# A mixture of experts on chosen tokens: gather and scatter by TensorE, sums by tokens

**Profiler page.** The page is one execution under the profiler, slowest core; times in us unless marked ns, Lnnn a source line. Parts: engine busy times, 40 slices in busy tenths (PEclk is TensorE's granted clock), DMA queues, the critical chain, the costliest instruction groups (busy, mean ns, idle before and its releaser), DMA issues.

```text
span 542.3 us, 12038 instructions
## 1 busy us (share of the span) xinstructions
PE 507.7 (94%) x4553; PEld 336.4 (62%) x4568; DVE 369.8 (68%) x813; ACT 228.3 (42%) x507; POOL 154.5 (28%) x261
## 2 busy tenths in 40 slices
PE   8999899989988999998799999999999888899996
PEld 3677576546864447876376666666665546666662
DVE  6887366745744978886256676767676586578886
ACT  1436643123563005676644333333332224756551
POOL 4455411025633016886201010101010241012110
PEclk9999999999999989998879999999999998999999
DMA  8960014320000000001002424242422010122411
GB/s 286 304 128 15 12 60 148 131 62 2 4 2 1 1 1 4 4 4 40 3 0 63 137 68 134 69 135 68 135 88 97 20 40 1 42 78 77 156 48 50
DMA packets 31268, 36.87 MB, mean 68 GB/s; under 512 B 2408, under 2 KB 25712, under 8 KB 31216
## 3 DMA queue, kind: packets, MB, share of 16 engines
q1 hardware_dynamic: 30048, 34.58, 21.1%
q10 hardware_dynamic: 1168, 1.58, 0.9%
HBM read 35.50 MB, written 0.66 MB: 67 GB/s over the span
## 4 chain that ended last, share of the span: by engine, by line
PE 75%; DVE 8%; issue 6%; POOL 6%; ACT 3%; DMA 2%; SPq 0%; POOLq 0%; DVEq 0%; ACTq 0%
PE psum L569 72%; DVE x_tok L1786 2%; DMA wT<-in_projections 1%; POOL rstd_slot L1398 1%; DVE x_norm L1520 1%; POOL rstd L1348 1%; PE psum L702 1%; POOL w_up_lo L1412 1%; POOL shift_slot L1400 1%; POOL x_tok L1383 1%; DVE hid L1640 0%; DVE stats L1510 0%; PE psum L782 0%; POOL rstd L1459 0%; POOL rstd_rms L1464 0%
## 5 line engine op out<-in xcount | busy, mean ns | idle before, releaser
L569 PE MATMUL psum<-xT_hi,w_up_lo 128*128 128x512 f32 x224 | 127.7, 570 | 3.5 <-ACT over L1218 1.9
L569 PE MATMUL psum<-hid,w_dn 128*128 128x512 f32 x224 | 112.3, 594 | 1.6 <-DVE hid L1662 0.7
L1412 POOL TENSOR_TENSOR w_up_lo<-w_up,w_up_hi 128x512 fp32r<-128x512 f32 (+1 forms) x32 | 38.8, 1213 | 222.2 <-ACT w_up_hi L1169 222.2
L1195 ACT ACTIVATE act_out<-psum 128x512 f32<-128x512 f32 x80 | 47.7, 597 | 118.1 <-PE psum L569 117.3
L1640 DVE TENSOR_TENSOR hid<-act_out,psum 128x512 f32<-128x512 f32 x80 | 54.9, 686 | 59.1 <-ACT act_out L1195 57.2
L569 PE MATMUL psum<-xT_lo,w_up_hi 128*128 128x512 f32 x224 | 90.5, 404 | 0.0
L569 PE MATMUL psum<-xT_hi,w_up_hi 128*128 128x512 f32 x224 | 89.5, 400 | 0.0
L1659 DVE TENSOR_TENSOR hid<-hid,comb_row 128x512 f32<-128x512 f32 x80 | 68.4, 865 | 1.9 <-ACT comb_row L1240 1.3
L569 PEld LDWEIGHTS psum<-xT_hi,w_up_lo 128*128 128x128 f32 x224 | 44.0, 196 | 33.8 <-issue 26.1
L569 PEld LDWEIGHTS psum<-xT_hi,w_up_hi 128*128 128x128 f32 x224 | 44.0, 196 | 27.2 <-issue 21.5
L1538 DVE TENSOR_REDUCE raw_max<-psum 128x8 f32<-128x512 f32 x64 | 41.2, 685 | 24.9 <-PE psum L569 24.9
(11 more groups left out here) (195 smaller groups left out, 774.1 us busy)
## 6 DMA issues: line engine op xcount, KB each, us to landing
comb_row<-combine SPq DMA_DIRECT2D x29, 512.0 KB, 3.9
v_blk<-in_value_zeros SPq DMA_DIRECT2D x2, 2048.0 KB, 18.1
w_up<-in_L_ffn_w SPq DMA_DIRECT2D x32, 128.0 KB, 2.1
w_dn<-in_L_ffn_w SPq DMA_DIRECT2D x16, 128.0 KB, 3.7
w_up<-in_L_ffn_mlp_w SPq DMA_DIRECT2D x8, 256.0 KB, 2.8
hid<-in_ctx SPq DMA_DIRECT2D x2, 512.0 KB, 15.3
w_up<-in_L_ffn_gate_up_proj SPq DMA_DIRECT2D x8, 128.0 KB, 2.6
w_dn<-in_L_ffn_mlp_w SPq DMA_DIRECT2D x8, 128.0 KB, 2.2
```

The lines of the kernel that those rows point to most:

```text
L569: return nc.tensor.matmul(o, l, r, start=start, stop=stop)
L1195: act.activation(act_out[:, j % 2, :], bank[2 * (j % 2)][:, :], ACT.Silu).then_inc(silu_ready, 1)
L1412: pool.tensor_tensor(w_up_lo[:, slot, 0:m], w_up[:, slot, 0:m], w_up_hi[:, slot, 0:m].bitcast(F32), ALU.subtract).then_inc(w_lo_ready[f], 1)
```

**Starting point.**

| What | Value |
|---|---|
| time, median of 3 runs (lowest to highest) | 543.59 us (543.52 to 544.48) |
| time of the profiled execution | 544.22 us |
| its span, mean granted TensorE clock | 542.3 us, 0.981 |
| busy over the span: PE, PE weight loads, DVE, ACT, POOL | 507.7, 336.4, 369.8, 228.3, 154.5 us |
| stretch 60 to 111 us (first mixture): PE busy, clock | 48.44 of 51 us, 1.00 |
| stretch 290 to 424 us (most of the second mixture): PE busy, DVE, ACT, POOL, clock | 133.64, 89.68, 41.45, 16.80 of 134 us, 1.00 |
| stretch 466 to 542.3 us (third mixture): PE busy, DVE, clock | 71.64, 60.09 of 76.3 us, 1.00 |

**Reference program.**

```python
# b, s, d = 16, 64, 128 here (seen as 4 x 256 in other layers); e = 16; cap = 32
router_logits = jax.nn.silu(hidden_states @ router_w1) @ router_w2
expert_probs = jax.nn.softmax(router_logits.transpose(0, 2, 1), axis=-1)
expert_weights, token_indices = jax.lax.top_k(expert_probs, cap)
expert_weights = expert_weights / (expert_weights.sum(-1, keepdims=True) + 1e-09)
expert_inputs = jax.vmap(lambda h, i: h[i])(hidden_states, token_indices)
gate = jax.nn.silu(jnp.einsum('becd,edf->becf', expert_inputs, w1))      # f = 256
value = jnp.einsum('becd,edf->becf', expert_inputs, w2)
expert_out = jnp.einsum('becf,efd->becd', gate * value, w3)
weighted = expert_out * expert_weights[..., None]
# and the weighted rows are added into the output at their tokens
```

**Modification.** Experts 0 and 1 of the second mixture stay dense. For experts 2 to 15 the chosen 512 tokens are numbered within their sequence (a product with a triangular matrix), 0/1 selection matrices are made by comparing these numbers with 1 to 32, TensorE gathers the tokens with them, the expert works on one group of 512 tokens, its down product comes out by rows of chosen tokens, and TensorE adds these rows to the tokens' sums with the transposed, weighted selection matrices. In all three mixtures a down product is turned over: the hidden values are the weights of four products of 128 columns, and sums come out by tokens, so that the copy and the transposes at the end go. In the third mixture the biases enter the sums by tokens as well. The loops over experts of the second mixture are written out. The layer norm before it writes its tiles to a tensor that the gather reads, and several new tensors lie in the memory of dead attention values. The multiplication by tokens' weights stays in the dense steps alone.

```diff
+FFN_DENSE = (8, 2, 8)
+SPARSE = FFN_E[1] - FFN_DENSE[1]
...
 def run_experts(eng, f, body):
-    n = FFN_E[f] // 2
-    if f != 1:
-        for e in range(n):
-            body(e, e == 0, e == n - 1)
-        return
-    body(0, True, False)
-    body(1, False, False)
-    with eng.Fori(2, n - 1) as e:
-        body(e, False, False)
-    body(n - 1, False, True)
+    n = FFN_DENSE[f] // 2
+    for e in range(n):
+        body(e, e == 0, e == n - 1)
...
# TensorE
                     for half in range(2):
-                        if f < 2:
-                            mm(bank[6 + half][:, :], dup_bf[:, 0:P], zero_bf[:, :].broadcast_to([P, HALF]), stop=False)
-                        else:
-                            mm(bank[6 + half][:, :], be[:, 1, :], combT[:, half * HALF:(half + 1) * HALF], stop=False)
+                        mm(bank[6 + half][:, :], dup_bf[:, 0:P], zero_bf[:, :].broadcast_to([P, HALF]), stop=False)
+                        for i in range(4 if f == 2 else 0):
+                            t = 4 * half + i
+                            mm(bank[6 + half][:, i * D:(i + 1) * D], combT[:, t * P:(t + 1) * P], be[:, 1, :],
+                               start=False, stop=False)
...
-                    mm(bank[6 + half][:, :], w_dn[:, slot, c, :], hid[:, ring_slot(f, e, j), :], start=False, stop=stop)\
-                        .then_inc(down_psum, 1)
+                    for i in range(4):
+                        ins = mm(tile_sums(f, 4 * half + i), hid[:, ring_slot(f, e, j), i * P:(i + 1) * P],
+                                 w_dn[:, slot, c, :], start=False, stop=stop and i == 3)
+                    ins.then_inc(down_psum, 1)
...
-                for half in range(2):
-                    pe.wait_ge(outT_ready, 2 * f + half + 1)
-                    for i in range(4):
-                        last = nc.tensor.transpose(bank[4 + half][:, i * P:(i + 1) * P],
-                                                   outT[:, (4 * half + i) * P:(4 * half + i + 1) * P], ident)
-                    last.then_inc(out_psum, 1)
+            def gather(pair, q):
...
+                src = pick[:, pair % 2, :, :].rearrange("p (e t) s -> p e t s", e=2)
+                for i in range(4):
+                    t = 4 * q + i
+                    for p2 in range(2):
+                        rows = slice(p2 * S, (p2 + 1) * S)
+                        dst = bank[4 + p2][:, 0:256].rearrange("p (e t s) -> p e t s", e=2, t=4)
+                        last = mm(dst[:, :, i, :], x_norm[rows, t, :], src[rows, :, t, :])
+                        if i == 3:
+                            last.then_inc(gather_psum, 1)
+
+            def chosen_up(n, c):
+                slot, pair = n % 2, n // 2
+                if c == 0:
+                    pe.wait_ge(w_lo_ready[1], n + 3)
+                    pe.wait_ge(xs_lo_ready, 2 * pair + 2)
+                if n == 0:
+                    pe.wait_ge(product_ready, states[1][0] + 7 + c)
+                else:
+                    pe.wait_ge(s_product_ready, 2 * n - 1 + c)
+                hi_x, lo_x = xs_hi[pair % 2][:, slot, :], xs_lo[pair % 2][:, slot, :]
+                for part in range(2):
+                    cols = slice(256 * part + c * P, 256 * part + (c + 1) * P)
+                    o = bank[2 * c + part]
+                    hi, lo = w_up_hi[:, slot, cols], w_up_lo[:, slot, cols]
+                    mm(o[:, :], lo, hi_x, stop=False)
+                    mm(o[:, :], hi, hi_x, start=False, stop=False)
+                    last = mm(o[:, :], hi, lo_x, start=False)
+                last.then_inc(s_up_psum, 1)
+
+            def chosen_down(n):
+                e = n + FFN_DENSE[1]
+                pe.wait_ge(dn_loaded[e % 2], 16 * (states[1][1] // 2 + 1 + e // 2))
+                pe.wait_ge(s_product_ready, 2 * n + 2)
+                pe.wait_ge(xs_lo_ready, min(n + 3, SPARSE))
+                after(pe, rows_copied, n)
+                for g in range(4):
+                    for c in range(2):
+                        last = mm(bank[4][:, g * D:(g + 1) * D], hid[:, (2 * n + c) % RING, g * P:(g + 1) * P],
+                                  w_dn[:, e % 2, c, :], start=c == 0, stop=c == 1)
+                last.then_inc(rows_psum, 1)
+
+            def picks_transposed(n):
...
+                for q in range(2):
+                    src = pick_w[:, n // 2 % 2, 8 * (n % 2) + 4 * q:8 * (n % 2) + 4 * q + 4, :]
+                    last = nc.tensor.transpose(bank[5][:, q * P:(q + 1) * P], src, ident)
+                last.then_inc(pickT_psum, 1)
+
+            def scatter(n):
+                u = n % 2
+                pe.wait_ge(rows_copied, n + 1)
+                pe.wait_ge(pickT_ready, n + 1)
+                for q in range(2):
+                    for odd in range(2):
+                        for r in range(2):
+                            for p2 in range(2):
+                                rows, toks = slice(S * r, S * (r + 1)), slice(S * p2, S * (p2 + 1))
+                                final = q == 1 and odd == 1
+                                last = mm(tile_sums(1, 4 * q + 2 * r + odd, p2), pickT[rows, u, q, odd, toks],
+                                          y_rows[rows, u, 2 * q + p2, :], start=False,
+                                          stop=final and n == SPARSE - 1)
...
+            def chosen_experts():
+                for n in range(SPARSE):
+                    chosen_up(n, 0)
+                    if n > 0:
+                        chosen_down(n - 1)
+                        picks_transposed(n - 1)
+                    chosen_up(n, 1)
+                    if n // 2 + 1 < SPARSE // 2:
+                        gather(n // 2 + 1, n % 2)
+                    if n > 0:
+                        scatter(n - 1)
+                picks_transposed(SPARSE - 1)
+                chosen_down(SPARSE - 1)
+                scatter(SPARSE - 1)
...
# ScalarE
-                for half in range(2):
-                    act.wait_ge(down_psum, pair0 + per * FFN_E[f] - chunks * (1 - half))
-                    act.copy(outT[:, half * HALF:(half + 1) * HALF], bank[6 + half][:, :]).then_inc(outT_ready, 1)
...
+            for n in range(SPARSE):
+                chosen_silu(n, 0)
+                if n > 0:
+                    chosen_rows(n - 1)
+                chosen_silu(n, 1)
+                if n // 2 + 1 < SPARSE // 2:
+                    gathered(n // 2 + 1, n % 2)
+                if n + 2 < SPARSE:
+                    split_chosen(n + 2)
+            chosen_rows(SPARSE - 1)
...
# VectorE
+            def chosen_experts():
+                for n in range(SPARSE):
+                    pair = n // 2
+                    for c in range(2):
+                        dve.wait_ge(s_silu_ready, 2 * n + c + 1)
...
+                        v.tensor_tensor(hid[:, (2 * n + c) % RING, :], act_out[:, c, :], bank[2 * c + 1][:, :], ALU.mult)\
+                            .then_inc(s_product_ready, 1)
+                        if c == 0 and n > 0:
+                            picks_copied(n - 1)
+                        if c == 0 and n % 2 == 0:
+                            picks_weighted(pair)
+                    if pair + 1 < SPARSE // 2:
+                        gathered(pair + 1, n % 2)
+                    if n % 2 == 1 and pair + 2 < SPARSE // 2:
+                        picks(pair + 2)
+                picks_copied(SPARSE - 1)
```

More of the change, by code:

```diff
@@ L56 @@
 L_TRI, L_ONE, L_SEL = 0, 64, 64 + 48
-L_N = 64 + 48 + 2 * P
+L_UPTO = 64 + 48 + 2 * P
+L_IOTA = L_UPTO + P
+L_ODD = L_IOTA + TOP_C
+L_N = L_ODD + 2
 ROWS_N = 24 + D + 4 * D
@@ L144, in late_constants @@
             c[rows % 32 == 4 + 2 * b + p2, at:at + S] = -1.0
+    c[:, L_UPTO:L_UPTO + P] = (rows[:, None] // S == rows[None, :] // S) & (rows[:, None] <= rows[None, :])
+    c[:, L_IOTA:L_IOTA + TOP_C] = np.arange(1, TOP_C + 1)
+    for i in range(2):
+        c[:, L_ODD + i] = rows // TOP_C % 2 == i
     return c
@@ L206, in rows_before @@
         slots = 2 if g == 1 else 4
-        count += sum(1 for n in range(1, FFN_E[g]) if n % slots == row)
+        count += sum(1 for n in range(1, FFN_DENSE[g]) if n % slots == row)
     return count
@@ L321, in build @@
         act_out = sb("act_out", [P, 2, HALF])
-        over = sb("over", [P, 2, HALF])
+        xs0_hi = sb("xs0_hi", [P, T], F32R)
+        xs0_lo = sb("xs0_lo", [P, T], F32R)
         lin = sb("lin", [P, 2, HALF])
@@ L335, in build, with dead_values @@
         rcol = sb("rcol", [P, 2])
+        arena = v_blk[:, 0:2, :, :].rearrange("p m j c -> p (m j c)")
+        def dead_values(at, n):
+            return arena[:, at:at + n]
+        over = dead_values(1024, 1024).rearrange("p (u c) -> p u c", u=2)
+        xs_hi = [x[:, :].rearrange("p (e s) -> p e s", e=2) for x in (xs0_hi, xT_hi)]
+        xs_lo = [x[:, :].rearrange("p (e s) -> p e s", e=2) for x in (xs0_lo, xT_lo)]
+        pick = dead_values(4096, 1024).rearrange("p (u n s) -> p u n s", u=2, s=TOP_C)
```

(137 more changed lines are left out.)

65 lines of the change are left out of this document (49 added, 16 removed).

**After the run.** The edit saved 4.3% of the run time.

The changed kernel takes 519.58 us (518.5 to 519.66, 4 runs) where the kernel before takes 543.94 us (543.52 to 544.48, 4 runs): a ratio of 0.9565, 95% interval 0.9536 to 0.9595. That is 24.4 us faster: inside the predicted range of 517 to 547 us, but more than twice the forecast gain of 10 us.

A forecast was written before the change was run, and what follows sets the result against it. The prediction took TensorE alone to bound the second mixture. Gains of 17.5 us (14 chosen experts) and 2.6 (ends), less 6.7, 1.0 and 2.5, made 10 us, about 533 us, 8 times in 10 between 517 and 547.

The forecast's parts named there:

- the scatter of a chosen expert: Second mixture: 32 records of 64 by 64 with 128 columns, a little under 0.06 us each, 1.6 us.
- TensorE alone sets the pace, and all waits are covered: Second mixture: TensorE is the limit; VectorE (about 3.5 us an expert) and ScalarE (3 us) stay below, their waits covered.
- The cost of a chosen expert: Second mixture: ups, down, gather, scatter and transposes total 7.7 us, 1.25 us less than before; 17.5 us over 14 experts.
- Down and transposes: Chosen expert: down as 8 products of 128 columns at 0.24 us, 1.9 us; two transposes at 0.17 us, 0.3 us.
- the gather: Chosen expert: 16 records on half the rows, a little over 0.06 us each, 1.1 us.
- the ups: Chosen expert: 12 up products on half the columns, 0.23 us per product, 2.8 us.
- Every dense down costs 0.12 us more: All three mixtures: four products at 0.24 us replace one of 0.84 us; 56 steps give back 6.7 us.
- 2.5 us of waiting before the first gathered tokens: Second mixture: a wait before the first gathered tokens are there gives back some 2.5 us.
- Ends without copy and transposes: First and third mixtures: copy (0.59 us) and transposes (0.67 us) between last down and addition go, saving 2.6 us.
- The bias sums at the start of the third mixture: Third mixture's start: bias sums give back 1 us.
- The way to the slower side: Gather and scatter: 64-row products do not overlap, 5.8 us instead of 2.7, kernel near 576 us; partly so, 551; slower 0.17.

**Why the kernel got faster by more than twice the forecast.**

**Main cause.** In the second mixture TensorE is the limit before and after, and 14 of its 16 experts now stream half the columns through it. An expert went from 8.96 to 7.28 us, 23.5 us over 14 experts, and the mixture from 149.54 to 126.86 us in the traces, 22.7 of the 24.4 us between them. With all experts dense and the rest of the change kept, the kernel took 540.07 us, a ratio of 0.9989 (0.9959 to 1.0019) to the kernel before, and its second mixture 149.55 us. What makes gather and scatter affordable is their order: with the same products ordered so that neighbours stand on one part of the array, the kernel took 543.78 us, a ratio of 1.0039 (1.0009 to 1.0069).

The forecast was 533 us, 10 us faster; measured were 519.58 us, 24.4 us faster. That TensorE's work sets the time, and that the chosen experts bring the gain, was right. What failed were the prices of small float32 products in its sum: the scatter of a chosen expert, put at 1.6 us, takes 1.03 us (8.0 us too much over 14 experts), and a dense down product in four pieces, put at 0.12 us more than in one, costs 0.03 to 0.04 us more (4.7 us too much over 56 steps). Starting from the 10 us forecast, 5.9 us for the chosen experts as a whole, 4.7 for the dense downs, 2.5 for a wait that did not come and 1.2 for the clock, less 0.5 for the ends, make 23.8 of the 24.4 us.

- *TensorE alone sets the pace, and all waits are covered.* Nearly so. One wait came, 0.45 us ahead of six of the seven pairs of experts, for the low parts of the gathered tokens. It bound: with three quarters of each scatter left out, it grew from 0.45 to 1.10 us and took up what one expert of each pair had gained.
- *The cost of a chosen expert, 7.7 us.* Too high by 0.4 us, or 5.9 us over 14 experts. The scatter was put at 1.6 us and takes 1.03; this is the largest error. Its price came from a form that splits the array in two (64 columns of weights on all rows), with a little off; in the kernel before, the records of that form start two at a time, 0.11 us apart. The scatter splits the array in four, and its records start four at a time, 0.11 us apart. When its neighbours stood on different row halves only, or on different column halves only, it took 1.53 and 1.52 us, near the forecast, and with four in a row on one quarter 2.49 us. Down and transposes were 2.2 us and are 1.92; the gather was right (1.1 against 1.04); the ups were a little low (2.8 against 3.04), since after a change from one kind of product to another the second up product starts 0.31 to 0.34 us after the first and not 0.23.
- *Every dense down costs 0.12 us more, 6.7 us.* The other failed step. The dense step went from 2.25 to 2.29 us in the third mixture, and from 2.24 to 2.27 us in the second, about 2 us over the 56 steps. The 0.24 us for a 128-column float32 product (two records) came from busy time over count in the kernel before, 1.95 us over one group of 16 records. The busy time of the group holds the last record's way through the array once (it lasts 0.275 us). The next operation starts 1.78 us after the first record, 0.11 us a record, and the sixteen down records of a chosen expert are followed by the transposes after the same 1.78 us. Four products at 0.22 us are 0.89 us, 0.05 more than the 0.84 us of one with 512 columns: a price too high by a tenth made the difference more than twice too high.
- *2.5 us of waiting before the first gathered tokens.* It did not come. The first up product of gathered tokens starts at 298.39 us, and the chain shows TensorE without a stop from 284.90 to 309.66 us; the downs of the dense experts, seven steps behind, stand directly before it. What is left of the mixture beside its experts is nearly the same: 14 experts at 7.28 us and eight dense steps at 2.27 us taken from 126.86 us leave 6.8 us, and 64 steps at 2.24 us taken from 149.54 us leave 6.2.
- *Ends without copy and transposes, 2.6 us.* Some 2.1 us: 1.24 at the first mixture, and at the third the time from its last activation to the second addition of the sums fell from 9.51 to 8.68 us. VectorE now has eight additions of the normed tokens (2.19 us) directly ahead of these two, which used to be done beside the copy.
- *The bias sums at the start of the third mixture, 1 us.* Right: they go from 1.91 us (472.95 to 474.86) in the kernel before to 2.81 us (445.87 to 448.68).
- *The clock.* 1.2 us of the profiled difference come from a stretch of 10 us before the second mixture in which the kernel before ran at a granted clock of 0.83 and the changed one at 1.00. No term of the sum had it. Which of the two a run meets varies: over 19 later runs the kernel before spread from 538.62 us at a mean clock of 0.995 to 544.67 us at 0.981. Against their median, 541.88 us, the changed kernel is 22.3 us faster, still more than twice the forecast.
- *The way to the slower side,* products that do not overlap (576 us), was the right risk to name. Ordered to overlap least, the kernel did lose all of its gain, but no more, since 32 records, ordered by quarter, cost 0.08 us each and not 0.12. One alone is near the forecast price (0.11 us from start to start within a quarter), but those at a change of quarter still overlap.

On overlap, the Trainium skill's page "TensorEngine Tiling (Array Packing)", section "Key Properties", says that tiles of the array operate independently and that different tiles can load weights and multiply in parallel. The scatter's 1.03 us with neighbours on four quarters, 1.52 on two halves and 2.49 on one quarter agree. On prices, the page "TensorE: Matmul & The Clock Gate", section "Step-by-step: what each phase is for", says that the drain of one matmul overlaps the fill of the next, and that an isolated one cannot hide it. The 16 records that are busy for 1.95 us, 0.12 us each, while one starts every 0.11 us, agree with that.

**What to carry to other kernels.**

Price a product by the distance between starts, not by busy time over count of a short group; the second holds the way of the last one through the array and overstated 128-column products by 10% here. Where the sum uses the difference of two such prices, that is enough to spoil it. When products use 64 rows or 64 columns of the array, put the loops over row half and column half innermost: against loops with both outermost that was 24 us of 520 here, and with one of them innermost in the scatter 3.8 and 4.5 us were lost. Gathering with 0/1 matrices on TensorE pays as soon as the columns that it saves (half an expert, 4.48 us here) cost more than gather, scatter, transposes and the wait, 2.4 us per expert here, and 2.8 with the down in smaller pieces and the changes between kinds of product.

**What the runs showed of the hardware.**

- The same 32 records of 64 by 64 with 128 columns took 1.03, 1.52 or 2.49 us, by order only.
- The gather's eight products (weights on 64 rows by 128 columns of the array, 64 columns streamed) took 1.04 us with neighbours on the two row halves by turns and 1.53 us with four in a row on one, a factor of 1.5.
- Records on different quarters start within 0.02 us of each other, four at a time, and the next four 0.11 us later; on one quarter each starts 0.11 us after the last.
- A float32 product of 512 columns and four of 128 columns with four sets of weights cost nearly the same: the weight loads (0.19 us each in the records) were hidden, at 0.03 to 0.04 us for the four.
- The granted clock fell at other places in other kernels: its mean was 0.83 from 190 to 200 us and 0.86 from 454 to 466 us in the kernel before, and 0.83 from 449 to 459 us in the changed one. TensorE was busy for 9.37 us from 185 to 195 us in the kernel before, and for all of 446 to 449 us in the changed one, at a clock of 1.00. In the low part up products start 0.43 us apart (455.25, 455.68 and 456.11 us in the kernel before) in place of 0.23, which is the lower level, 1.2 GHz.
